# A Mamba, attention and expert kernel: 128-row dt product, more product and state tiles, ring loads before small weights, a written order for each kind of pass

**Profiler page.** One profiled execution on the slowest core, in us unless ns is written; L12 is line 12 of the kernel. 1 busy time (PEld: TensorE's weight loads), 2 busy tenths in 40 slices (PEclk: granted clock), 3 DMA queues, 4 the chain that ended last, 5 costly groups with the idle time before them and its releaser, 6 DMA issues. The chain is left out here.

```text
span 1864.2 us, 24264 instructions
## 1 busy us (share of the span) xinstructions
PE 1635.7 (88%) x8352; PEld 765.6 (41%) x8352; DVE 1468.0 (79%) x2032; ACT 1099.5 (59%) x1474; POOL 750.1 (40%) x601
## 2 busy tenths in 40 slices
PE   3454588999999999999998999899998998899888
PEld 1120134444444445443544445344544444444545
DVE  2999798789996999789997999799988998631514
ACT  3544486568745786569746785578746872452132
POOL 0555454435533453435533453435534453300102
PEclk7655699999998999999999999999999999999999
DMA  7999998678856794778766794779667794400000
GB/s 192 241 248 234 257 236 202 180 183 201 200 144 159 185 233 130 188 187 206 191 153 172 194 241 102 199 177 227 170 154 191 192 229 113 109 0 0 1 7 6
DMA packets 107886, 309.17 MB, mean 166 GB/s; under 512 B 15971, under 2 KB 32245, under 8 KB 107765
## 3 DMA queue, kind: packets, MB, share of 16 engines
q1 hardware_dynamic: 93556, 279.32, 61.9%
q10 hardware_dynamic: 14208, 28.32, 4.7%
HBM read 287.67 MB, written 19.92 MB: 165 GB/s over the span
## 5 line engine op out<-in xcount | busy, mean ns | idle before, releaser
L1531 POOL TENSOR_TENSOR sb_hc<-sb_hst,sb_crep 128x512 f32<-128x512 f32 x512 | 654.2, 1282 | 880.5 <-DVE sb_hst L1259 623.2
L1259 DVE TENSOR_TENSOR_SCAN sb_hst<-sb_ring,ps_in 128x512 f32<-128x512 f32 x512 | 620.1, 1211 | 20.9 <-ACT sb_ring L947 16.0
L947 ACT ACTIVATE sb_ring<-sb_ring,sb_A 128x512 f32<-128x512 f32 x512 | 345.8, 713 | 211.8 <-DMA sb_ring<-spread_dram 189.7
L1251 DVE TENSOR_TENSOR ps_in<-sb_ring,ps_brow 128x512 f32<-128x512 f32 x512 | 354.9, 693 | 30.6 <-DMA sb_ring<-spread_dram 18.3
L924 ACT ACT_TABLE_LOAD x230 | 295.1, 1283 | 13.6 <-DVE sb_xd L1310 3.2
L858 PE MATMUL ps_pair<-sb_mix,sb_ew 128*128 128x512 f32 x512 | 250.4, 623 | 6.6 <-DVE sb_g L1348 2.7
L637 PE MATMUL ps_y<-sb_hc,sb_const 128*32 128x512 f32 x1024 | 149.8, 659 | 64.3 <-POOL sb_hc L1531 54.7
L799 PE MATMUL ps_pair<-sb_g,sb_h 128*128 128x512 f32 x320 | 160.6, 625 | 21.9 <-ACT sb_mix L1105 15.4
L787 PE MATMUL ps_pair<-sb_h,sb_g 128*128 128x512 f32 (+3 forms) x512 | 164.4, 452 | 8.2 <-DVE sb_nmax L1400 4.3
L858 PEld LDWEIGHTS ps_pair<-sb_mix,sb_ew 128*128 128x128 f32 x512 | 94.1, 196 | 147.0 <-issue 103.1
L878 PEld LDWEIGHTS ps_pair<-sb_ew,sb_eh 128*128 128x128 f32 x1024 | 120.4, 192 | 21.3 <-issue 18.4
(11 more groups left out here) (208 smaller groups left out, 1890.7 us busy)
## 6 DMA issues: line engine op xcount, KB each, us to landing
sb_ring<-spread_dram SPq DMA_DIRECT2D x512, 512.0 KB, 6.0
spread_dram<-sb_dd ACTq DMA_DIRECT2D x32, 512.0 KB, 6.6
sb_brep<-cut_dram ACTq DMA_DIRECT2D x16, 256.0 KB, 7.4
sb_crep<-cut_dram ACTq DMA_DIRECT2D x16, 256.0 KB, 8.0
sb_xtok<-in_L_attn_x_dram SPq DMA_DIRECT2D x8, 256.0 KB, 4.8
sb_ew<-in_L_ffn_w_dram SPq DMA_DIRECT2D x2, 1024.0 KB, 12.3
out_dram<-sb_yy ACTq DMA_DIRECT2D x8, 256.0 KB, 5.1
sb_h<-in_L_ffn_h_w_dram SPq DMA_DIRECT2D x1, 1024.0 KB, 7.9
```

The costliest lines, as they stand in the source:

```text
L947: act.activation(ring[:, n % RING, 0, :], ring[:, n % RING, 0, :], ACT.Exp, scale=A[d][:, g:g + 1]).then_inc(sem["dA"], 1)
L1251: dve.tensor_tensor(ps_in[n % 2][:], ring[:, n % RING, 1, :], ps_brow[:], ALU.mult).then_inc(sem["dbu"], 1)
L1259: dve.tensor_tensor_scan(hst[:, HST_SLOT[n], :], ring[:, n % RING, 0, :], ps_in[n % 2][:], 0.0, ALU.mult, ALU.add).then_inc(sem["scan"], 1)
L1531: pool.tensor_tensor(hc[:, n % 6, :], hst[:, HST_SLOT[n], :], crep[n // NU][:], ALU.mult).then_inc(sem["hc"], 1)
```

**Starting point.**

| what | before |
|---|---|
| median of 3 runs | 1865.23 us |
| the profiled execution, its own time | 1865.98 us |
| its span | 1864.2 us |
| TensorE busy | 1635.7 us (88%) |
| VectorE busy | 1468.0 us (79%) |
| ScalarE busy | 1099.5 us (59%) |
| GpSimd busy | 750.1 us (40%) |

**Computes.**

```python
def _selective_scan(u, dt, A, Bm, Cm, Dp):
    def step(h, inp):
        u_t, dt_t, B_t, C_t = inp
        dA = jnp.exp(dt_t[:, :, None] * A)
        h = dA * h + (dt_t * u_t)[:, :, None] * B_t[:, None, :]
        y = jnp.einsum('bds,bs->bd', h, C_t)
        return (h, y)
    ...
    return ys.transpose(1, 0, 2) + u * Dp

def _mamba(x, Win, convw, convb, Wx, Wdt, bdt, Alog, Dp, Wout):
    xz = x @ Win
    xi, z = jnp.split(xz, 2, axis=-1)
    xi = jax.nn.silu(_causal_dwconv(xi, convw, convb))
    xdbc = xi @ Wx
    dt_in = xdbc[..., :DT_RANK]
    Bm = xdbc[..., DT_RANK:DT_RANK + D_STATE]
    Cm = xdbc[..., DT_RANK + D_STATE:]
    dt = jax.nn.softplus(dt_in @ Wdt + bdt)
    A = -jnp.exp(Alog)
    y = _selective_scan(xi, dt, A, Bm, Cm, Dp)
    return y * jax.nn.silu(z) @ Wout
...
x = _layernorm(x + _L0_attn_ref(x, ...))
x = _layernorm(x + _L0_ffn_ref(x, ...))
x = _layernorm(x + _L1_attn_ref(x, ...))
x = _layernorm(x + _L1_ffn_ref(x, ...))
```

**Modification.** The B, C and dt rows of a direction (`xd`) and the dt weights (`wdt`) get tiles of their own with 128 partitions, and the dt product runs over all 128 rows (the rows beyond 41 are zero in the weights). The products with C have eight tiles in place of six and the states four in place of three. Of the 26 later weight loads 13 are issued ahead of the first ring load and 13 behind the sixth; the next sequence's tokens are loaded behind the seventh ring load in each pass, not the third. The second, final and flush passes have orders of their own, and the orders of the first and the middle passes are rewritten; `without` and `final` are gone. In the excerpt the long strings are cut; ScalarE, VectorE and GpSimd call the new orders as TensorE does.

```diff
-RING, HST = 6, 3
-HST_SLOT = [n % HST for n in range(UNITS - 1)] + [1]
+RING, HST, HC = 6, 4, 8
+HST_SLOT = [n % HST for n in range(UNITS)]
...
 ORDER = dict(
     PE=(
-        "xxxxxxuxrxxruxrxhrurhxrhruhxxrrrruhxrrhhurhruxrrruhxruxxrxxhxrxhxurrxhxrrrrrxrrrrrrrrrrrhruhhruhrhurrrruhrrrrr"
+        "xxxxxuxxrxxruxxrhrurhxrhruxxrrhrurhxrrhrrxuuhxrrrruurxhxxhhxrxxhxurrxhrrrrrrrxrrrrrrrrrhrhhruurhhurrrruhxrrrrr"
         "urru"),
...
-def without(order, streams):
-
-    return "".join(c for c in order if c not in streams)
-
-
-def final(order):
-
-
-    kept = itertools.count()
-    return "".join(c for c in order if c != "h" or next(kept) <= len(ONE))
...
+SECOND_ORDER = dict(
+    PE=(
+        "urrrhrhrurhruurrrrhhrrurhrhhuurhrrruurhrhrrurrrrrrhrrrrrrrrrrhrhhruurhhurrruhrrrrrrurru"),
...
+FINAL_ORDER = dict(
+    PE=(
+        "xxxxxuxxxrxruxrxhrrhxrurhhxxrrrruuxrrhhxrrxuurhrrrhuuxrxxrxxxxrrxrrurrrrrhrrrrrrrrruurrrrurrrrrrurrxuruxr"),
...
+FLUSH_ORDER = dict(
+    PE=(
+        "xxxxxxxrxxrxrxrrxrrxxrrrrxrrrrxrrxrrxxrxxxrxxrrxrrrrrrrrxrrrrrrrrrrrrxrrrrrrrrrr"),
+    ACT=(
+        "xxxxxxxrrrxxxxrrxrrxrrrrxxrrrrxrxrrrxxrxxrrrxrrrrrrrrrrxxxrrrrrrrxxrrrrrrrrrrrrr"),
+    DVE=(
+        "xxxxrxxxxxrxxrrxrrrrxxrrrrrrxrxxrxxrrrxrxxxrxrrxrrrrrrrrrrrrrrrrrrrrxrrxrrrrrrrr"),
+    POOL=(
+        "xrxrxrrrrxrrxrrrrxxxrxrrrxrxrxxrrrxrxrxrrrrrxrrrrrrrrrxrxrrxrrxxxxrrxrrrrrxrrrxr"))
...
-SECOND, _after = place(section(without(ORDER["PE"], "x")), later(_after))
+SECOND, _after = place(section(SECOND_ORDER["PE"]), later(_after))
...
-FINAL, _after = place(section(final(ORDER["PE"])), later(_after))
-FLUSH, _after = place(section(without(ORDER["PE"], "ugh")), later(_after))
+FINAL, _after = place(section(FINAL_ORDER["PE"]), later(_after))
+FLUSH, _after = place(section(FLUSH_ORDER["PE"]), later(_after))
...
-        wdt = sb("wdt", [64 + R + 2 * S + 1, DI])
+        wdt = [sb(f"wdt{d}", [P, DI]) for d in range(2)]
...
-        xd = sb("xd", [P, T])
+        xd = [sb(f"xd{d}", [P, T]) for d in range(2)]
...
-        hc = sb("hc", [P, 6, T])
+        hc = sb("hc", [P, HC, T])
...
+        EARLY = 13
...
-                    (wdt[64 * d:64 * d + R, :], a[f"{pre}_Wdt"]),
-                    (wdt[64 * d + R + 2 * S:64 * d + R + 2 * S + 1, :], a[f"{pre}_bdt"].rearrange("(o c) -> o c", o=1))])
+                    (wdt[d][0:R, :], a[f"{pre}_Wdt"]),
+                    (wdt[d][R + 2 * S:R + 2 * S + 1, :], a[f"{pre}_bdt"].rearrange("(o c) -> o c", o=1))])
...
-                for dst, src in later:
+                for dst, src in later[:EARLY]:
                     sp.dma_start(dst, src).then_inc(w_later, 16)
...
                     load(at(0), n)
+                    if n == RING - 1:
+                        with nc.allow_non_contiguous_dma(reason="per-channel vectors, once"):
+                            for dst, src in weights:
+                                sp.dma_start(dst, src).then_inc(w_later, 16)
                     if n % 4 == 3:
                         for dst, src in itertools.islice(more, 1):
                             sp.dma_start(dst, src).then_inc(w_experts, 16)
-                    if n == 2 and nxt:
+                    if n == RING and nxt:
...
-            sequence(counts(0), True, a["x"][1:2])
+            sequence(counts(0), True, a["x"][1:2], weights=later[EARLY:])
...
-                        slice(64 * d, 64 * d + R + 2 * S))
-                yield
-                yield
-                rows = slice(64 * d, 64 * d + R + 2 * S + 1)
+                        slice(0, R + 2 * S))
+                yield
+                yield
                 for h in range(NH):
                     pe.wait_ge(sem["xd"], row("xd", d + 1))
-                    product(f"dtp{NH * d + h}", [wdt[rows, h * P:(h + 1) * P]], [xd[rows, :]])
+                    product(f"dtp{NH * d + h}", [wdt[d][:, h * P:(h + 1) * P]], [xd[d][:]])
...
-                    ins = pe.matmul(ps_y[32 * q:32 * q + 32, :], red, hc[:, (4 * k + q) % 6, :],
+                    ins = pe.matmul(ps_y[32 * q:32 * q + 32, :], red, hc[:, (4 * k + q) % HC, :],
...
                 yield
-                rows = slice(64 * d, 64 * d + R + 2 * S)
-                dve.wait_ge(sem["cut"], row("cut", 16 * d - 16))
+                rows = slice(0, R + 2 * S)
+                dve.wait_ge(sem["cut"], row("cut", 16 * (d + 1) - PER["cut"]))
                 dve.wait_ge(sem["full_h"], row("full_h", tab[f"x{d}"][2] + 1))
-                dve.tensor_copy(xd[rows, :], bank[tab[f"x{d}"][0][0]][rows, :]).then_inc(sem["xd"], 1)
+                dve.tensor_copy(xd[d][rows, :], bank[tab[f"x{d}"][0][0]][rows, :]).then_inc(sem["xd"], 1)
...
-            pool.memset(wdt[:], 0.0).then_inc(w_zero, 1)
-            pool.memset(xd[:], 1.0)
+            pool.memset(wdt[0][:], 0.0)
+            pool.memset(wdt[1][:], 0.0).then_inc(w_zero, 1)
+            for d in range(2):
+                pool.memset(xd[d][:], 1.0)
...
-                pool.wait_ge(sem["y_red"], row("y_red", (n - 6) // 4 + 1 if n >= 6 else 0))
-                pool.tensor_tensor(hc[:, n % 6, :], hst[:, HST_SLOT[n], :], crep[n // NU][:], ALU.mult
+                pool.wait_ge(sem["y_red"], row("y_red", (n - HC) // 4 + 1))
+                pool.tensor_tensor(hc[:, n % HC, :], hst[:, HST_SLOT[n], :], crep[n // NU][:], ALU.mult
                                    ).then_inc(sem["hc"], 1)
```

More of the change, by code:

```diff
@@ L235 @@
     PE=(
-        "xxxxxxuxrxxruxrxhrurhxrhruhxxrrrruhxrrhhurhruxrrruhxruxxrxxhxrxhxurrxhxrrrrrxrrrrrrrrrrrhruhhruhrhurrrruhrrrrr"
+        "xxxxxuxxrxxruxxrhrurhxrhruxxrrhrurhxrrhrrxuuhxrrrruurxhxxhhxrxxhxurrxhrrrrrrrxrrrrrrrrrhrhhruurhhurrrruhxrrrrr"
         "urru"),
     ACT=(
-        "uxxxxuuxxxuuxurruuxuruhruuxruhxxrrhuhuuxxxruurxruruuhuhruuruhurururuuururuuxurhxuuuhxxruhxuxrhururrhxruuuruhrx"
-        "ruururrrrrrrrrxxrrhhrhuurhururuuruxrrruuururruuhurru"),
+        "xxxxuxuuxxuxuruuruuurhruxxurxuhxruruuuxrhxurruhuuhuuxrruuurxururhuhuruhrhuxururuuuxxurhruhrurrxuhxruurrxrrrurr"
@@ L241 @@
+        "rrxuxhrurruxururxurhhrhrhruruuuxruruurruruuuuhrururr"),
     DVE=(
-        "uxxurxxxuuguuuxxuuuuuxuxuuruxururxuuxhururuuxuuuhuhuruuhuxuuurruuuurruuxuhuguuuuuuuuuhuuxuhuuuuuuruuuhuuuuuhrr"
-        "ruxguxuuurrrruhruuxxuxxuurrxhxuuruuxrurrururrrxrrruhrrurrurruhuuurxhhhuuuuurruuuhururguruuuuruuuuururuurruuuuu"
-        "uruurhuuru"),
+        "uxxxuruxxuguuuxuxuuuuxuxurxuurxuuuhuxrruruuuhuuhuurxuruuuxuuhruuuurruruuuxruuruuuuuuuuurrguhuruhxuuuhuhxxuruuu"
+        "uuuuuuuuxruruguhuuxxuuhxxrhxuurruxuurrrurrurrurrrurururrxrrrhuhxuuhhuuurruuurruuuuuruuuguruhruuruhrruuuuuuuuuu"
@@ L245 @@
+        "uuhuruurur"),
     POOL=(
-        "rrurxruuuxxuxruuxurruuuurruuurrxxrxuuxxruuxuuuuruuuuuuxurrrurruxruuxuuxxrrxurxruxruxruxxruxxrrxuururrrrrrruuxu"
-        "urururururuurrururxrrrrruruuuruuuu"))
+        "ruurruuxxurruxrxruuuxuxuuxuurxrxrxruurruxuuuuruuxxruxxuuuruuxuxxuuuurxurrxuurxrxuuxrxrrrurrurxurruuuuurrruurux"
+        "rrruurrururrrruurrurruuruuururuxrr"))
 TURN_ORDER = dict(
     PE=(
-        "hthttttuththutuuuthththuutthttthtuuhthuuhuhuhuhhhhtuu"),
+        "hthutthuhtttttuthtuhuhtttuutthututhhuthuthhhuuhhhuhuu"),
@@ L251 @@
     ACT=(
-        "uhututuhtuuutuuuthtututuuuuhuutuuhtuuuuuutuuhhuuuuuuuuutuhhtuhhuuuuuutuuhhuuuuuuuhuuuttuthhutuuhhuuu"),
+        "uuhuutuhuuututuuutuuuhhuutttutuuthuutuuuhuthuututuutuuuuuuuuuuuuthhuuhhuuhuuuuuuuuhhutuhutuuuhuuhtuh"),
     DVE=(
-        "tutuhuuuuhuguuutuuuthuuutuuuuuuutuuuuuutuuuuutuhuguuuuutuutuuuuuhuuuuhuuututuuthuttuuutuuuuuhuhutuuuuuguuuuuut"
-        "uuuuuuhuuuuuuhhuuuuuuuuhuuuuuuuuuuguhuuuuhhuuuuuhuuuuuhuuu"),
+        "uuuuhuuuuututuutuguuuutuuuuututuuuhuuuhuuuuuuututuuutuuuhuutuughuuutuuutuhtuuhuuutuhutuuuhuuuuuutuuuuuguhuuuuu"
@@ L256 @@
+        "uutuuuuuutuuuhuuuuuuuuuuuuuhuuuhuuuuuhguuuuuhuuuuhuuuuhhuu"),
     POOL=(
         "uuuuuuuuuuuuuuuuuuuuuuuuuuuuuuuuuuuuuuuuuuuuuuuuuuuuuuuuuuuuuuuu"))
-def without(order, streams):
-    return "".join(c for c in order if c not in streams)
-def final(order):
-    kept = itertools.count()
-    return "".join(c for c in order if c != "h" or next(kept) <= len(ONE))
+SECOND_ORDER = dict(
+    PE=(
+        "urrrhrhrurhruurrrrhhrrurhrhhuurhrrruurhrhrrurrrrrrhrrrrrrrrrrhrhhruurhhurrruhrrrrrrurru"),
+    ACT=(
+        "uuurruuuruhuruurhuhuuururuurhruuruururuuhruuururhuuhurrururuhhuuhrrhurruuuuhhrrrurrrururruurrrururrrhrhrhuurhu"
+        "ruruurruuruuurhurruruurur"),
+    DVE=(
+        "uuguuuuurururruuuuuhuhuuuruuuuuuuuuurruhhuruuuruuuuurruuruuuruuruuuuuhuguuuruhrruuuuuuuhuuuruuruuuhuurhuugurhh"
+        "urruurrururruuurururrrurrurrururhrrhrhuuuuhuuuuuuuuruuuuuuuhguuurrrruuuhuururuuuuuuuruhruruur"),
+    POOL=(
+        "uruuururruuuuuuuuurrrrurruuruuruurrrruuuurrruuuruuuuruuurururrruuururuurrrrrrurrruuururuuuurrrrrurruurruururuu"
+        "uuuurrr"))
@@ new lines @@
+FINAL_ORDER = dict(
+    PE=(
+        "xxxxxuxxxrxruxrxhrrhxrurhhxxrrrruuxrrhhxrrxuurhrrrhuuxrxxrxxxxrrxrrurrrrrhrrrrrrrrruurrrrurrrrrrurrxuruxr"),
+    ACT=(
```

(39 more changed lines are left out.)

**After the run.** Change in run time: -1.8%.

The changed kernel took 1833.59 us (median of four runs, 1828.66 to 1835.36), the kernel before 1865.60 us beside it: a ratio of 0.9823 with a 95% interval of 0.9801 to 0.9845, 32 us or 1.8% faster. Its profiled execution took 1835.36 us, with a span of 1833.4 us.

What follows compares the result with a forecast made beforehand. From about 300 us TensorE was taken to bound the kernel; in the first pass DMA is full and TensorE waits for the recurrence. Terms 4 + 2 + 15 + 6 = 27 us gave 1838 us, between 1814 and 1863.

Steps and rivals of the forecast that it cites:

- Orders of the middle passes: Five middle passes: new orders give back a third of TensorE's idle time, 3 us each, 15 us; largest, least certain term.
- Second, final and flush pass: Orders of their own, replacing ones cut out of an order made for four streams, give 6 us of idle time.
- More tiles remove waits that are mostly off the path; they are worth what the orders make of them.: Eight product and four state tiles remove GpSimd and VectorE waits mostly off the path; no separate gain in the sum.
- Ring loads ahead of the small weights: First pass: first ring load can leave some 7 us sooner; 4 us counted, as DMA is full.
- The dt product: TensorE's 64 dt instructions over 128 rows save 45 ns each, 2.9 us, of which 2 us counted.
- The way to the slower side: Middle passes: TensorE steps ahead of unready ScalarE or VectorE results add 3 us each, ending at 1871 us; slower: chance 0.13.

**Why the prediction was right, and which of its steps were not.**

**The main cause is the new orders together with more product tiles: the orders need the tiles.** With only the orders and the tile counts changed the kernel took 1843.96 us (ratio 0.9875), with only the orders changed 1997.05 us (1.0676), and the whole change took 1833.59 us (0.9823). The new order of the middle passes puts two of TensorE's reductions, of four products each, directly behind each other at three places of a pass, and the old order nowhere. With eight product tiles all eight products of such a pair are there, and both reductions run in 1.92 us. With six, GpSimd must make the last two in tiles that the first reduction frees. TensorE then waited 5.28, 2.72 and 2.71 us at the three pairs of a middle pass, and the pass took 220.95 us in place of 201.36; 11.8 us of the difference were idle time, and 7.8 us busy time at a granted clock of 0.96 in place of 1.00. The kernel with six product tiles and all else changed took 1958.38 us (1.0493).

The other direction is not settled. With the tiles, the loads and the dt product changed and the old orders kept, the kernel took 1867.30 us (0.9993). In its trace the five middle passes were 9.9 us shorter than before, but the first pass was 10.6 us longer, since the old first order waits for weights that now load late. What the tiles alone are worth under the old orders no run shows.

**The time and the direction** were forecast rightly: 1838 us was named, 1833.59 us measured, and the sum was made of stages whose measured changes add up to nearly the same. That agreement is partly luck. The gain did not come mainly from idle time, as the forecast had it, and what the tiles do was wrong.

**Orders of the middle passes, 3 us each, 15 us in all, from TensorE's idle time.** The five passes gave 19.2 us, but only 5.6 us of it from idle time (46.12 to 40.50 us in all five); 13.6 us came from busy time (986.19 to 972.58). The forecast had said that only idle time could be won there, and so held busy time fixed. At the full clock a pass went from 205.05 to 201.36 us, 1.8 us of it idle and 1.9 us busy time. Nor is all of that the orders': with all but the orders changed such a pass took 203.76 us, 8.56 us of it idle. The orders took the last 2.4 us, 1.0 of idle and 1.4 of busy time; an estimate of 5 x 1.0 = 5 us of idle time stands against their 15. TensorE's longest wait in such a pass, for a result of ScalarE (`sb_mix`), was 2.3 us before, 1.1 us with all but the orders changed, and is gone with the new orders. That the same matmuls took less because they followed each other differently is a reading; the dt product is the one case traced.

**Second, final and flush pass, 6 us of idle time.** The sum came out at 4.6 + 6.6 - 4.4 = 6.8 us, which is luck. Idle time fell by 3.0 us in the final pass (15.86 to 12.87), rose by 1.2 us in the second (30.70 to 31.86) and stayed in the flush (16.15 and 16.13), 1.8 us of the 6. The flush went the wrong way, from 182.24 to 186.68 us: its mean clock fell from 0.98 to 0.95 and its busy time rose by 4.5 us. So an order written for the flush alone did not lower its waiting. With the old orders and all else changed, final pass, flush and tail together took 439.07 us, and with the new orders 443.00 us (before, 443.70): here the new orders cost time.

**"More tiles remove waits that are mostly off the path; they are worth what the orders make of them."** This is the step that failed. The words left room for orders that use the tiles, but the forecast put them at nothing and did not see that the new orders cannot do without them: with both old tile counts the changed kernel took 1975.90 us (1.0584), with six product tiles alone 1958.38 us. Under the old orders the step is near the mark, as far as is shown: GpSimd's 37.2 us of waiting for reductions fell to 0.6 us in a pass, and the pass by 1.3 us, to which the dt product and the loads also add. The forecast priced the tiles by the waits of the kernel before, and a tile count has to be priced in the order that will run on it. The Trainium skill, Perfetto Trace Analysis, § Optimization Strategy, says that the same gap repeating over a stretch, on the engine that should be saturated, can mean too little SBUF or PSUM for the next tile. The trace with six tiles agrees for the new orders: TensorE waited for products three times in each of the five middle passes, 10.7 to 11.0 us together, and in the traced pass with eight tiles not at all. In the kernel before the regular gap, 20.0 us at its longest in each middle pass, was GpSimd's, and TensorE did not wait for it.

**Ring loads ahead of the small weights, 4 of 7 us.** The load did leave 6.9 us sooner (31.83 us, of 38.73), and the first pass ended 6.2 us sooner. Next to none of that is shown to be the loads'. With the old first order the same load positions, with the new tiles and dt product, made the first pass 10.6 us longer, as VectorE stood 20.4 us for the last small weight. With new orders and tiles but the old positions and a dt product over 41 rows the second pass began at 191.67 us; with the new positions and 41 rows it began at 191.53 us. The whole kernel's difference between these two was 0.16%, 3 us, inside the intervals. The gain of the first pass goes with the new first order, which begins the recurrence at 34.64 us in place of 45.69, and at 33.84 us with the old load positions. DMA is full from the first ring loads on (a share of 1.00 from 34.64 to 118.41 us), which was the reason given for counting only part.

**The dt product, 2 us.** The direction was right and the size too small: with 41 rows the changed kernel took 1840.64 us (0.9859), 0.36% or 6.7 us above the whole change, with intervals that just touch. The forecast took the longer matmul (637 against 592 ns) for the cost; the mean fell only to 628 ns. A saving that the traces do show is in the start of the next product, which came 0.96 us after the dt product's in place of 1.05, or 0.85 in place of 1.05 where a 128-row product also stood in front, and in total 0.76 us in a middle pass at the full clock. The five middle passes together differed by 2.0 us and the second pass by 4.4 us at another granted clock (0.92 and 0.96), so what makes up the 6.7 us stays open in part. The Trainium skill, TensorE: Matmul & The Clock Gate, § Architectural detail, says that TensorE's queue can pull weight loads ahead of matmuls in flight. The trace agrees where the row counts are equal: the next weights load at 729.56 us, their matmul starts at 729.82 us, and the dt product ahead of it ends at 729.99 us. Behind a 41-row matmul the load and the matmul both start at 737.39 us.

**The way to the slower side** was that an order puts a TensorE step ahead of a ScalarE or VectorE result that is not there, and ends at 1871 us. By its own terms 3 us more in each of five passes, with the other 12 us of gains kept, gives 1865 - 12 + 15 = 1868 us. It did not come about in the whole change. Something like it happened with the new orders on the old tiles, with GpSimd's product as the missing result, and at 129 us rather than the 6 us of slowing that was named.

**What to carry to other kernels.**

An issue order and the number of buffers between the engines are one design: test them together, since here the new orders were 7% slower on the old tiles and 1.25% faster on the new ones. Count in the order how many items the bounding engine takes in one go: two reductions side by side read eight products, and six tiles cannot hold them. A consumer that does not bound the kernel could wait 37 us a pass under the old order of which taking the wait away, with two other changes, won back 1.3 us; under the new order 26.3 us of the same wait went with a kernel 7% slower. A ratio near 1 can hide a gain and a loss: cut the trace into stages. When an order is written for a stage, look at the granted clock of that stage as well as at its gaps.

**What the runs showed of the hardware that was not expected.**

- A product over 41 rows delays the product behind it: the next one started 0.09 us later where TensorE had stood waiting ahead of the dt product, 0.20 us later where a 128-row product ran ahead of it, and a full-clock pass with four such products was 0.76 us longer.
- The granted clock of the flush followed its order. With the old order it was 0.98 in both traces that have it (182.24 and 182.08 us long). With the new order it was 0.95 or 0.96 in six traces (183.85 to 186.91 us long). In the changed kernel the mean from 1725 to 1736 us is 0.69, so TensorE ran for (1 - 0.69) x 2 x 11 = 6.8 us of it at 1.2 GHz. Ahead of the fall, at about 1725 us, it had been busy for 7.90 of 10 us, with a wait of 2.10 us for the split maxima at their end; it came back to the full clock at about 1732 us:

```profile
1715.00:1725.00 10.00, 7.90 (x30) 3.86 (x30) 7.17 (x12) 0.00 (x0) 0.00 (x0) 1.00 0.00 0
1725.00:1736.00 11.00, 8.68 (x34) 3.60 (x38) 2.08 (x13) 2.60 (x5) 0.00 (x0) 0.69 0.08 24
```

- The clock in the second pass differed between traces as well. Its first half took 84.60 us at 0.90 in the changed kernel and 89.41 us at 0.82 with the dt product over 41 rows. Over the whole kernel the clock was 0.949 to 0.952 in the four runs of the changed kernel and 0.943 to 0.945 in the four with 41 rows, so it is more than the chance of one execution. Whether the row count does that, and by what way, stays open. It also means that part of the 6.7 us of the dt product may be the clock's.
